# First statistics ahead of a constants' product, first weight pair split in two, third filter layer ahead of a convolution

**Trace summary.** How to read it: one execution, slowest core, us unless ns; L and a number is a source line. 1 busy time by engine, 2 the same in 40 slices (tenths; PEclk the granted TensorE clock), 3 DMA queues, 4 the chain that set the end, 5 groups by cost and what they waited for, 6 DMA issues and landing times.

```text
span 394.2 us, 5936 instructions; the slowest of 8 cores (390.9 to 394.2 us)
## 1 busy us (share of the span) xinstructions
PE 366.2 (93%) x1876; PEld 205.8 (52%) x1876; DVE 321.1 (81%) x512; ACT 155.7 (39%) x188; POOL 63.5 (16%) x50
## 2 busy tenths in 40 slices
PE   2399999899998999899998998999999999999995
PEld 0386344584786588772344743444454444444441
DVE  2889789969999999999977988988876666666667
ACT  2448623564440062642055466566722222222220
POOL 1211110000000223100034606754410000000000
PEclk9999999999999999999999999999999999999999
DMA  7992337300000003204803401531000200000002
GB/s 178 315 285 75 76 62 221 84 0 0 2 0 1 2 0 82 79 2 116 289 6 107 147 15 53 164 106 56 0 2 2 96 10 2 1 2 0 1 2 107
DMA packets 17097, 27.09 MB, mean 69 GB/s; under 512 B 3109, under 2 KB 8357, under 8 KB 16810
## 3 DMA queue, kind: packets, MB, share of 16 engines
q1 hardware_dynamic: 16130, 23.30, 19.0%
q0 software_dynamic: 640, 3.28, 3.8%
q10 hardware_dynamic: 296, 0.12, 0.1%
HBM read 22.96 MB, written 2.10 MB: 64 GB/s over the span
## 4 chain that ended last, share of the span: by engine, by line
PE 50%; DVE 28%; issue 10%; DMA 4%; POOL 4%; ACT 2%; DVEq 1%; ACTq 0%; POOLq 0%; SPq 0%
PE ps L392 13%; PE ps L394 13%; PE ps L393 13%; PE ps L580 5%; PE ps L468 3%; DMA inw_f<-in_in_w 2%; DVE xres L1387 2%; DVE prod L1096 2%; DVE y_parts L1193 2%; POOL rstd L1470 2%; DMA consts<-in_consts 1%; POOL y L1460 1%; DVE xt_lo L992 1%; PE ps L594 1%; DVE stats L937 1%
## 5 line engine op out<-in xcount | busy, mean ns | idle before, releaser
L1387 DVE SCALAR_TENSOR_TENSOR xres<-ps,pick,xres 128x512 f32<-128x512 f32 x128 | 86.8, 742 | 0.3 <-DVE rstd L932 0.3
L468 PE MATMUL ps<-z,fwd 128*128 128x256 f32 x256 | 56.9, 381 | 3.8 <-DVE prod L1100 1.7
L877 ACT ACTIVATE relu<-ps,b 128x512 f32<-128x512 f32 x32 | 22.0, 687 | 91.6 <-PE ps L394 91.6
L1373 DVE TENSOR_TENSOR hid_lo<-relu,hid_hi 128x512 f16<-128x512 f32 x32 | 25.9, 811 | 39.0 <-ACT hid_hi L880 39.0
L468 PEld LDWEIGHTS ps<-z,fwd 128*128 128x128 f32 x256 | 48.1, 190 | 12.5 <-issue 6.2
L392 PE MATMUL ps<-ht_hi,w_hi 128*128 128x512 f16 (+1 forms) x136 | 49.8, 366 | 0.1
L394 PE MATMUL ps<-ht_hi,w_lo 128*128 128x512 f16 (+1 forms) x136 | 49.8, 366 | 0.0
L393 PE MATMUL ps<-ht_lo,w_hi 128*128 128x512 f16 (+1 forms) x136 | 49.8, 366 | 0.0
L392 PE MATMUL ps<-w_hi,hid_hi 128*128 128x512 f16 x128 | 48.5, 379 | 0.8 <-DVE xres L1387 0.6
L394 PE MATMUL ps<-w_hi,hid_lo 128*128 128x512 f16 x128 | 48.5, 379 | 0.0
L393 PE MATMUL ps<-w_lo,hid_hi 128*128 128x512 f16 x128 | 48.5, 379 | 0.0
(11 more groups left out here) (181 smaller groups left out, 564.9 us busy)
## 6 DMA issues: line engine op xcount, KB each, us to landing
wst<-in_w1t SPq DMA_DIRECT2D x8, 512.0 KB, 3.9
wst<-in_w2t SPq DMA_DIRECT2D x8, 512.0 KB, 3.8
x_sb<-in_x SPq DMA_DIRECT2D x8, 256.0 KB, 8.1
inw_f<-in_in_w SPq DMA_DIRECT2D x2, 1024.0 KB, 12.4
decay<-in_decay SPq DMA_DIRECT2D x4, 512.0 KB, 14.4
xres<-in_x SPq DMA_DIRECT2D x8, 256.0 KB, 7.7
out<-xres SPq DMA_DIRECT2D x8, 256.0 KB, 2.1
inw_f<-in_in_w SPq DMA_DIRECT2D x2, 512.0 KB, 9.9
```

The costliest lines, as they stand in the source:

```text
L468: last = mm(o, fwd[:, at, :], z[Z_OF[kind, h]][:, pos, src, :], start=src == 0, stop=src == 1)
L877: fn(relu[n % 2][:, :], bank(B_HID[n % 3]), ACT.Relu, bias=b1[:, n % NE:n % NE + 1]).then_inc(h_r, 1)
L1373: tt(hid_lo[n % NHB][:, :], relu[n % 2][:, :], hid_hi[n % NHB][:, :], ALU.subtract).then_inc(h_l, 1)
L1387: stt(x1, bank(B_ACC + t), pick[m][:, t * NE + e:t * NE + e + 1], x1, ALU.mult, ALU.add).then_inc(o_d, 1)
```

**Timings so far.**

| | before |
|---|---|
| median of 3 runs | 395.47 us (395.08 to 395.76) |
| profiled execution, its time / span of its slowest core (7) | 395.73 / 394.2 us |
| spans of the eight cores | 390.9 to 394.2 us |
| busy: TensorE (PE) / DVE / ScalarE (ACT) / POOL | 366.2 (93%) / 321.1 (81%) / 155.7 (39%) / 63.5 (16%) |
| PE busy in 0 to 24 us, 24 to 37, 37 to 47, 47 to 73.7 | 10.05, 13.00, 9.83, 24.88 us |
| DVE busy in the same stretches | 13.95, 11.16, 8.65, 23.60 us |
| granted TensorE clock in them | 1.00 |

**Task.**

```python
# x: (8, 1024, 512), float32
n  = layernorm(x)
up = n @ in_w + in_b                            # (b, 1024, 1536)
uc = short_conv3(up, short_w) + short_b         # causal, 3 taps per channel
x0, x1, v = split(uc, 3)
h = sin(freq * (z @ mlp_w1 + mlp_b1))           # filter network on positions, width 64
h = sin(freq * (h @ mlp_w2 + mlp_b2))
h = sin(freq * (h @ mlp_w3 + mlp_b3))
k = ((h @ mlp_wo) * decay).T
vx = v * x1
y = irfft(rfft(vx, 2048) * rfft(k, 2048))[..., :1024] + vx * filt_bias
x = x + (y * x0) @ out_w + out_b
n = layernorm(x)
mask = top4(softmax(n @ router_w.T + router_b))  # of 16 experts
x = x + (mask * relu(n @ w1.T + b1)) @ w2.T + b2
```

**Modification.** Three moves; no arithmetic is added or taken away.

1. DVE takes the statistics of tiles 0 and 1 before it waits for the constants and multiplies `f_bias`, and aggregates after that.
2. The first half of the last third of `in_w` is split by 128 columns on ScalarE and DVE: two pieces of 4x128 elements per partition in place of one of 4x256. ScalarE's `norm_x(2)` stands between the two pieces. DVE makes both lo pieces ahead of the statistics of tiles 4 and 5 (before, one piece while POOL computed that pair's power, where `split_x(2)` now stands). TensorE runs `project_pair(1, 0)` ahead of the transposes of tiles 4 and 5. The counts that later waits use go up by one.
3. DVE's list `filter_steps(1), low_inw(1, ...), short_conv(0), short_conv(1), filter_steps(2)` becomes `filter_steps(1), short_conv(0), low_inw(1, ...), filter_steps(2), short_conv(1)`.

```diff
             def wait_third(s):
-                pe.wait_ge(inw_l[third], g // 2 + 1)
+                pe.wait_ge(inw_l[third], g // 2 + (2 if third == 2 else 1))
...
             project_pair(0, 0)
+            pe.wait_ge(inw_l[2], 2)
+            project_pair(1, 0)
             for t in range(4, 6):
                 transpose_x(t)
-            project_pair(1, 0)
...
             def split_inw(c, first, end):
-                act.wait_ge(inw_in[c, first if c == 2 else 0], 16)
+                act.wait_ge(inw_in[c, first // 2 * 2 if c == 2 else 0], 16)
...
-            split_inw(2, 0, 2)
+            split_inw(2, 0, 1)
             norm_x(2)
+            split_inw(2, 1, 2)
...
-            act.wait_ge(inw_l[2], 2)
+            act.wait_ge(inw_l[2], 3)
             evacuate(0)
...
-            dve.wait_ge(const_in, 16)
-            tt(f_bias[:, :], mlp_v[:, 0:3], mlp_v[:, 3:4].to_broadcast([P, 3]), ALU.mult).then_inc(fb_set, 1)
-
...
-            stats_pair(0)
+            stats_x(0)
+            stats_x(1)
+            dve.wait_ge(const_in, 16)
+            tt(f_bias[:, :], mlp_v[:, 0:3], mlp_v[:, 3:4].to_broadcast([P, 3]), ALU.mult).then_inc(fb_set, 1)
+            join_pair(0)
...
             split_x(1)
+            low_inw(2, 0, 0, 1)
+            low_inw(2, 1, 1, 2)
             stats_pair(4)
-            root_x(2, lambda: low_inw(2, 0, 0, 2))
+            root_x(2, lambda: split_x(2))
             norm_x(5)
-            split_x(2)
             split_x(3)
...
             conv_tables()
-            low_inw(2, 1, 2, 4)
+            low_inw(2, 2, 2, 4)
             filter_steps(1, range(5))
+            short_conv(0)
             low_inw(1, 1, 2, 4)
-            short_conv(0)
+            filter_steps(2, range(5))
             short_conv(1)
-            filter_steps(2, range(5))
```

**Effect.** Change in run time: -0.77%.

The changed kernel takes 392.35 us (median of 4 runs, 391.91 to 392.62) where the kernel before took 395.51 us beside it: a ratio of 0.9923, 95% interval 0.9908 to 0.9938. That is 3.2 us or 0.8% faster; the prediction said 393.0 us, between 391.7 and 394.7. In some of the later executions one or more neighbouring pairs of cores ran at a lower granted clock (mostly 0.93 or less); the times in this document are of executions without such a pair, the core spans are of the cores outside it, and a dash in a table stands where a kernel had no such execution.

A forecast was written before the change was run, and what follows sets the result against it. Up to the taps, waits through DVE with short POOL and ACT steps were taken to bound the kernel. Terms of 1.35, 0.62 and about 0.7 make 2.7 us: 395.5 to 392.8, stated as 393.0 us, between 391.7 and 394.7.

The forecast's parts named there:

- The sum of 2.7 us: Waits of 1.35 and 0.62 us plus about 0.7 us from the start; 395.5 less 2.7 gives 392.8 us.
- Start: Opening: statistics no longer wait for the constants; aggregation about 1.2 us earlier on core 7, about 0.7 us reaching PE.
- First projection: Opening: PE's 1.35 us wait for DVE's lo part goes, with both pieces made before the fifth tile's statistics.
- the chain of waits runs through DVE: Opening up to the taps: waits were said to run through DVE, with short POOL and ACT steps.
- PE about 2 us ahead when it reaches the full projections.: End of the opening: PE expected to reach the full projections about 2 us earlier.
- Filter: Third filter layer before the taps: PE's 0.62 us wait for the sine goes; DVE's other 2 us are off PE's path.
- The counter-case: Delayed fourth-block evacuation and later statistics make PE wait some 3 us anew: 396.5 us; chance of slower overall 0.04.
- The same chain carries it to the end: After the taps: weights' first third transfers from 58.46 us for 9.48 us, forward transform waits behind its split; gains kept.

**Why the prediction was right, and where a term was off.**

The main cause of the measured 3.2 us: the opening, up to the first tap, became shorter at three places by 0.55, 0.69 and 0.56 us on the mean core, and nothing behind it gives that back. These 1.8 us, with 0.29 us of waits for a transfer and 0.35 us at one gap far behind the edits, make the 2.4 us by which the mean core is shorter in the two profiled runs; the slowest core is 3.1 us shorter. With each move alone the mean core span fell by 0.51 us (statistics ahead of the constants), 0.79 us (first weights split and made earlier) and 0.57 us (third filter layer ahead of the second convolution), together 1.87 us; with all three it fell by 2.10 and 2.15 us in two later groups of runs. No one move is the gain.

Point by point:

- **The time, 393.0 us forecast, 392.35 us measured.** Direction, range and size held. Part of that is luck: the term for the first projection was 0.66 us too large, and 0.29 and 0.35 us behind the taps, which the sum didn't have, made up for it. The sum of 2.7 us was cut by a little for cores that gain less; in this measurement the slowest core gained more than the mean, 3.1 against 2.4 us.
- **Start: 1.2 us on the slowest core, 0.7 of them reaching PE.** The size held: 0.5 us of mean span with this move alone, 0.6 us at the fourth tile's statistics over eleven profiled runs. The forecast gave no reason why only a part would reach PE, and it is not that other engines take up the rest: the aggregation did move up by 1.1 us on the mean core (1.68 on core 7), but the statistics of the third tile stand inside the first pair's root on VectorE and wait for that tile to land. In the changed kernel five of eight cores waited 0.20 to 2.86 us there, before the change three cores 0.22 to 0.47 us. The bound moved from the constants' transfer to that of x.
- **First projection: PE's wait of 1.35 us goes.** This is the term that was mis-sized. The wait went, and the first projection started 3.67 us earlier on core 7, but waits of 1.57 and 1.18 us appeared ahead of the later transposes. Counted from the fourth tile's statistics, the first matmul of 512 columns came 0.69 us earlier on the mean core, half of the 1.35. The wait counted only on cores where PE's own work bounded the stretch from there on (core 3: 24.70 us before, 23.49 after); on core 7, from which it was read, VectorE's list bounded it, and the stretch went from 23.79 to 23.52 us. What that list lost, some 0.26 us, is another thing: VectorE stopped standing in GpSimd's way (the power took 0.71 us where it had taken 1.58), and a split moved into the time of that power. The warning sign was on record: the prediction itself said that the chain of waits runs through DVE, and then added up a wait of PE.
- **"PE about 2 us ahead when it reaches the full projections."** On core 7 it was 1.96 us, on the mean core 1.24.
- **Filter: PE's wait of 0.62 us goes, the 2 us on DVE are worth nothing more.** Right: 0.56 us from the first 512-column matmul to the taps on the mean core, in the changed kernel as with this move alone (11.56 us in both). The counter-case, that the convolution now delays the fourth block's evacuation, showed as a wait of 1.96 us on ScalarE, which cost nothing.
- **The same chain carries it to the end.** The gain did reach the end, but the chain named, taps, transfer of the first third of the weights, forward transform, bounds only some cores. On six of eight cores of the kernel before TensorE's own projections filled the 24.67 us from taps to transform; only on cores 4 and 7 did the transfer add 1.2 and 1.5 us. Both ways move with the taps, so the conclusion stood.
- **Not foreseen: 0.35 us behind the forward transform.** Kernels with the second move have 320.2 us from there to the end on the mean core, those without it 320.5 to 320.7. The place is one gap on VectorE (told under what the runs showed of the hardware).

What stays open: the size at the slowest core. The 3.2 us come from four runs of each kernel. In the two later groups, which give core spans of the changed kernel but no time of the whole chip, the slower core of each neighbouring pair fell by 2.2 and 2.3 us, the faster one by 2.0; an estimate for the slowest of eight cores, drawn from these pairs, is 2.1 us. So about 1 us of the first measurement was not seen again. The waits for late transfers had almost gone in the changed kernel (mean 0.05 us against 0.34), but not with any part of it. Whether the difference is chance or lies in the chip, no run shows.

**What to carry to other kernels.**

A wait on one engine is worth what it shows only where that engine bounds the stretch, and that can differ from core to core: before adding it to a sum, look at whose list the next thing it waits for hangs on, and count from an event on that engine. What stands "meanwhile" inside another engine's turn should neither share its port (two SBUF inputs on VectorE made GpSimd's power 0.87 us longer here) nor wait for data that may be late. And on several cores the time is that of the slowest: compare the mean span as well, for a gain in the one is not always a gain in the other.

**What the runs showed of the hardware that was not expected.**

**A gap on VectorE that comes and goes with an unrelated instruction.** On core 0 of the kernel before, some 70 us behind the last edited place:

```profile
114.46 1.28 DVE L1000 SCALAR_TENSOR_TENSOR x<-up_x,consts,x 128x1023 f32<-128x1023 f32 x1
116.20 1.28 DVE L1003 SCALAR_TENSOR_TENSOR x<-up_x,consts,x 128x1022 f32<-128x1022 f32 x1 [0.46 <-DVE x L1000]
```

The same two on core 0 of the changed kernel:

```profile
112.84 1.28 DVE L1002 SCALAR_TENSOR_TENSOR x<-up_x,consts,x 128x1023 f32<-128x1023 f32 x1
114.22 1.28 DVE L1005 SCALAR_TENSOR_TENSOR x<-up_x,consts,x 128x1022 f32<-128x1022 f32 x1
```

From start to start it is 1.74 us in the one and 1.38 in the other. The gap stands on all eight cores in the five profiled runs of kernels without the second move, and on none in the six with it; the second move puts one more instruction into VectorE's list. It fits a position in the instruction stream rather than data or waits. One more sign points there: the DMA record of every core has packets of 8192 bytes of the kind "instruction", and the one nearest to this place starts 0.6 to 0.9 us after the delayed instruction in all kernels with the gap, and 1.2 to 1.5 us before the same instruction in all kernels without it. That the one causes the other was not tried.

**TensorE's slow start.** On core 3 of the kernel before, the 256-column matmuls take 0.42 us each and start 0.21 us apart until 25.6 us; afterwards it is 0.27 and 0.11 us. 256 columns in 0.21 us are 1.2 columns per ns, in 0.11 us about 2.4: TensorE's lower and upper level (1.2 and 2.4 GHz). On core 5 they change at 22.98 us. PE had been at work with pauses since the first transposes, at 11 to 12 us. In the changed kernel that change comes between 17.2 and 21.0 us on its eight cores. The granted clock in the rows is 1.00, the upper level, all the while, so here it has to be read from the matmuls themselves. In the kernel before, the stretch from the fourth tile's statistics to the first 512-column matmul was 24.7 us on core 3 and 23.9 on core 5; in the changed kernel, where VectorE bounds it, 23.5 on every core. So the slow start shows in the time only where PE bounds the stretch; what it costs there was not measured by itself.

**The later core of a pair mostly pays for the transfer.** The 1 MB load of the first third of the weights took longer from its issue to its landing on that core of each two neighbours (0 and 1, 2 and 3, and so on) that had issued it later, each counted from the start of its own span. That is so in 36 of the 44 pairs of the eleven profiled runs, and in all sixteen of the kernel before, the changed one, and the two runs of the one without the first move. In the kernel before, it took 9.5 us on core 7, which issued at 58.46, and 6.1 on core 6, at 57.15. The Trainium skill (HBM Reference, "Specifications (TRN2)") says that two NeuronCores of a domain share its bandwidth; these pairs agree with that, though nothing here tests why it is the later one that pays. So a core that is late already mostly loses more.
